# v and u of batches 1 to 7 in two halves of the array's rows and a place of z's ring, with two layers of batch 6 behind the last tile and another norm

### What is the reference?

```python
x = layernorm(x + gnn(x, adj))          # x (64, 128, 64), adj (64, 128, 128), f32; layernorm over the last axis, eps 1e-5

# gnn: for every pair (i, j) of the 128 nodes of a batch, H = 128
e_in = concatenate([innode, outnode], axis=-1)          # x of one node, x of the other: 128 features
node2edge = relu(e_in @ W_e1 + b_e1)
edge2edge = relu(node2edge @ W_e2 + b_e2)
out = einsum('bij,bijh->bjh', adj, edge2edge)
out = relu(out @ W_n1 + b_n1)
out = relu(out @ W_n2 + b_n2)
out = concatenate([x, out], axis=-1) @ W_out + b_out
```

### Which lines change?

The inputs of batches 1 to 7 are laid twice, on partitions 0 to 63 and 64 to 127 (`x_two`), and so are the two weights (`w_two_sb`). The product of v uses the first 64 rows of the array, the product of u the other 64. Both write to a place of z's ring in the order of tiles instead of `node_bank`, and three of the four parts come one or two tiles later. The bias of the first layer no longer is a row of ones: half of it is added to v and half to u as ScalarE saves them. `x_sb`, with its ones, is loaded by one transfer. Of batch 6, the first node layer runs at tile 10 of batch 7 and the other two behind the last tile, around the first layer of batch 7. The norm takes the reciprocal root on ScalarE and improves it on VectorE in two steps in place of three; its sums and roots have two buffers, and a group of two batches is scaled by one instruction.

```diff
-PE_VU, PE_ROWS = (8, 29, 52, 84), 21
+PE_VU, PE_ROWS = (8, 30, 54, 86), 21
...
+PE_SIX, ACT_SIX = 10, 6
...
-DVE_NORM = (29, 30, 30, 31, 31)
...
+DVE_NORM = (29, 30, 31, 31)
...
+        x_two = sb("x_two", [2 * F, B - 1, N])
+        w_two_sb = sb("w_two_sb", [2 * F, H + 1])
+        w_two, b_e1 = w_two_sb[:, 0:H], w_two_sb[:, H:H + 1]
+        half_b = sb("half_b", [H, 1])
...
-        total = sb("total", [N, 2])
+        total_of = sb("total", [N, 2, 2])
+        root_of = sb("root", [N, 2, 2])
...
+        def in_order(tile):
+
+            return tile + sum(after < tile for after in PE_VU)
+
+        def vu_order(part):
+            return PE_VU[part] + 1 + part
+
         def z_of(tile):
-            return z_ps[:, tile % Z_RING]
+            return z_ps[:, in_order(tile) % Z_RING]
+
+        def vu_ps(part):
+            slot = z_ps[:, vu_order(part) % Z_RING].rearrange("p j i -> p (j i)")
+            return slot.rearrange("p (s b n) -> p s b n", s=2, n=N)
...
+        def layer_done(g, layer):
+
+            order = [(h, k) for h in range(LAST) for k in range(3)]
+            order.insert(order.index((LAST - 1, 2)), (LAST, 0))
+            order += [(LAST, 1), (LAST, 2)]
+            return order.index((g, layer)) + 1
...
+                to = slice(some.start - 1, some.stop - 1)
+                sp.dma_start(x_two[:, to], x_twice[:, to]).then_inc(x_in[part], DMA)
...
                 if t == 5:
+                    sp.dma_start(w_two_sb[:], two_pack).then_inc(two_pack_in, DMA)
...
-                    sp.dma_start(x_sb[:, 0:1], x_ones[:, 0:1]).then_inc(x0_in, DMA)
+                    sp.dma_start(x_sb[:], x_ones).then_inc(x_ones_in, DMA)
...
-            nc.scalar.activation(root_in[:], root_in[:], ACT.Sqrt)
+            nc.scalar.activation(root_in[:], root_in[:], ACT.Abs_reciprocal_sqrt)
...
             def save_vu(part):
                 lo, hi = PARTS[part]
+                if part == 0:
+                    act.wait_ge(two_pack_in, DMA)
+                    nc.scalar.activation(half_b[:], b_e1, ACT.Copy, scale=0.5).then_inc(half_b_set, 1)
+                    act.wait_ge(half_b_set, 1)
                 act.wait_ge(vu_done, part + 2)
-                src = node_bank[:].rearrange("p (s b n) -> p s b n", s=2, b=2)[:, :, 0:hi - lo, :]
-                nc.scalar.activation(vu[:, part, :, 0:hi - lo, :], src, ACT.Copy).then_inc(vu_saved, 1)
+                nc.scalar.activation(vu[:, part, :, 0:hi - lo, :], vu_ps(part)[:, :, 0:hi - lo, :], ACT.Identity,
+                                     bias=half_b[:]).then_inc(vu_saved, 1)
...
-                act.wait_ge(node_mm, 3 * g + layer + 1)
+                act.wait_ge(node_mm, layer_done(g, layer))
...
-            def root(g):
+            def roots(g):
                 size = len(GROUPS[g])
-                act.wait_ge(node_mm, 3 * g + 3)
-                if g:
-                    act.wait_ge(norm_step, NORM * g)
+                total, root = total_of[:, g % 2], root_of[:, g % 2]
+                act.wait_ge(node_mm, layer_done(g, 2))
+                if g >= 2:
+                    act.wait_ge(norm_step, NORM * (g - 1))
                 for k in range(size):
                     ins = nc.scalar.activation(squares[:, k, :], dev_ps(g)[:, k * F:(k + 1) * F], ACT.Square,
                                                accum_out=total[:, k:k + 1])
                 ins.then_inc(squared, 1)
                 act.wait_ge(squared, g + 1)
                 act.wait_ge(eps_set, 1)
-                nc.scalar.activation(std2(g)[:, 0:size], total[:, 0:size], ACT.Sqrt, bias=quarter_eps[:],
-                                     scale=0.25 / F).then_inc(root_done, 1)
+                nc.scalar.activation(root[:, 0:size], total[:, 0:size], ACT.Abs_reciprocal_sqrt,
+                                     bias=four_eps[:], scale=4.0 / F).then_inc(root_done, 1)
...
-                    if b in ends and p in ACT_NODE:
+                    if b in ends and ends[b] < LAST - 1 and p in ACT_NODE:
                         node_relu(ends[b], ACT_NODE.index(p))
+                    if b == B - 1 and p == ACT_SIX:
+                        node_relu(LAST - 1, 0)
                     if b in ends and p == ACT_ROOT and ends[b] < LAST - 1:
-                        root(ends[b])
+                        roots(ends[b])
...
+            node_relu(LAST - 1, 1)
             node_relu(LAST, 0)
-            root(LAST - 1)
+            roots(LAST - 1)
             node_relu(LAST, 1)
-            root(LAST)
+            roots(LAST)
...
             def norm(g, step):
                 size = len(GROUPS[g])
+                total, root = total_of[:, g % 2], root_of[:, g % 2]
                 if step == 0:
                     dve.wait_ge(squared, g + 1)
-                    for k in range(size):
-                        ins = nc.vector.tensor_scalar(var4[:, k:k + 1], total[:, k:k + 1], 0.25 / F, 0.25 * LN_EPS,
-                                                      ALU.mult, ALU.add)
+                    ins = nc.vector.scalar_tensor_tensor(out=var4[:, 0:size], in0=total[:, 0:size], scalar=-4.0 / F,
+                                                         in1=less_eps[:, 0:size], op0=ALU.mult, op1=ALU.add)
                 if step == 1:
                     dve.wait_ge(root_done, g + 1)
-                    ins = nc.vector.reciprocal(inv2[:, 0:size], std2(g)[:, 0:size])
+                    dve.wait_ge(norm_step, NORM * g + 1)
+                    for k in range(size):
+                        ins = nc.vector.scalar_tensor_tensor(
+                            out=error[:, k:k + 1], in0=var4[:, k:k + 1], scalar=root[:, k:k + 1],
+                            in1=root[:, k:k + 1], op0=ALU.mult, op1=ALU.mult)
                 if step == 2:
                     dve.wait_ge(norm_step, NORM * g + 2)
-                    for k in range(size):
-                        ins = nc.vector.scalar_tensor_tensor(
-                            out=std[:, k:k + 1], in0=var4[:, k:k + 1], scalar=inv2[:, k:k + 1],
-                            in1=std2(g)[:, k:k + 1], op0=ALU.mult, op1=ALU.add)
+                    ins = nc.vector.scalar_tensor_tensor(
+                        out=rstd[:, 0:size], in0=error[:, 0:size], scalar=3.0, in1=root[:, 0:size],
+                        op0=ALU.add, op1=ALU.mult)
                 if step == 3:
                     dve.wait_ge(norm_step, NORM * g + 3)
-                    ins = nc.vector.reciprocal(rstd[:, 0:size], std[:, 0:size])
-                if step == 4:
-                    dve.wait_ge(norm_step, NORM * g + 4)
                     if g >= 2:
                         dve.wait_ge(stored[g % 2], DMA * (g // 2))
-                    for k in range(size):
-                        ins = nc.vector.tensor_scalar(y_out[:, g % 2, k, :], dev_ps(g)[:, k * F:(k + 1) * F],
-                                                      rstd[:, k:k + 1], None, ALU.mult)
+                    if size > 1:
+                        ins = nc.vector.tensor_tensor(
+                            y_out[:, g % 2, 0:size, :], dev_ps(g)[:, 0:size * F].rearrange("p (k f) -> p k f", k=size),
+                            rstd[:, 0:size].unsqueeze(2).to_broadcast([N, size, F]), op=ALU.mult)
+                    else:
+                        ins = nc.vector.tensor_scalar(y_out[:, g % 2, 0, :], dev_ps(g)[:, 0:F], rstd[:, 0:1], None,
+                                                      ALU.mult)
                 ins.then_inc(norm_step, 1)
...
-                    pe.wait_ge(first_saved, 1)
-                if part == 1:
-                    pe.wait_ge(rows_saved, 1)
-                if part > 1:
-                    pe.wait_ge(norm_step, NORM * (part - 1))
-                for side, w in enumerate((w_v, w_u)):
-                    ins = nc.tensor.matmul(node_bank[:, side * 2 * N:(side * 2 + hi - lo) * N], w,
-                                           flat(x_sb[:, lo:hi]), start=True, stop=True)
+                    pe.wait_ge(two_pack_in, DMA)
+                slot_free(vu_order(part), 1)
+                for side in range(2):
+                    half = slice(side * F, side * F + F)
+                    ins = nc.tensor.matmul(flat(vu_ps(part)[:, side, 0:hi - lo, :]), w_two[half],
+                                           flat(x_two[half, lo - 1:hi - 1]), start=True, stop=True)
                 ins.then_inc(vu_done, 1)
 
+            def slot_free(place, half):
+                before = place - Z_RING
+                for part in range(len(PARTS)):
+                    if vu_order(part) == before:
+                        pe.wait_ge(vu_saved, part + 1)
+                        return
+                pe.wait_ge(z_free, freed(before - sum(vu_order(part) < before for part in range(len(PARTS))), half))
+
             def bias_rows():
-                pe.wait_ge(vu_saved, 1)
+                pe.wait_ge(first_saved, 1)
...
                 if tile >= Z_RING:
-                    pe.wait_ge(z_free, freed(tile - Z_RING, half))
```

(45 more changed lines are left out.)

### What did one profiled run look like?

One profiled execution on the slowest core, in us unless ns is written; L12 is line 12 of the kernel. 1 busy time (PEld: TensorE's weight loads), 2 busy tenths in 40 slices (PEclk: granted clock), 3 DMA queues, 4 the chain that ended last, 5 costly groups with the idle time before them and its releaser, 6 DMA issues.

```text
span 245.9 us, 3895 instructions; the slowest of 8 cores (244.3 to 245.9 us)
## 1 busy us (share of the span) xinstructions
PE 239.5 (97%) x618; PEld 115.0 (47%) x618; DVE 235.5 (96%) x1318; ACT 233.6 (95%) x917; POOL 223.9 (91%) x77
## 2 busy tenths in 40 slices
PE   8999999999999999999999999999999999999982
PEld 7545444444444454544444445444444445444451
DVE  3999999999999989999999999999999999999993
ACT  3989999999999999999999999999999999999992
POOL 1999999999999999999999999999999999999200
PEclk9999999999999999999999999999999999999997
DMA  5999999999999999999999999989999999400000
GB/s 157 293 311 333 352 325 339 334 328 335 349 324 323 342 324 311 328 342 350 339 301 366 327 337 357 340 225 313 349 321 327 327 362 313 162 7 3 0 0 11
DMA packets 12763, 68.78 MB, mean 280 GB/s; under 512 B 2427, under 2 KB 3778, under 8 KB 5314
## 3 DMA queue, kind: packets, MB, share of 16 engines
q1 hardware_dynamic: 12738, 68.53, 84.4%
HBM read 68.26 MB, written 0.26 MB: 279 GB/s over the span
## 4 chain that ended last, share of the span: by engine, by line
PE 95%; DVE 2%; issue 1%; ACT 0%; ACTq 0%
PE z_ps L567 88%; PE z_ps L564 1%; PE node_bank L536 1%; PE z_ps L619 1%; DVE z_ps L470 1%; DVE prod L470 1%; PE node_bank L614 1%; PE node_bank L605 1%; PE node_bank L601 1%; PE node_bank L597 1%; PE node_bank L577 1%; PE node_bank L523 0%; ACT squares L386 0%; DVE y_out L500 0%; PE act_bank L601 0%
## 5 line engine op out<-in xcount | busy, mean ns | idle before, releaser
L567 PE MATMUL z_ps<-y_ring,edge_sb 128*128 128x512 f32 x506 | 221.1, 594 | 0.0
L300 POOL TENSOR_TENSOR y_ring<-vu 128x2048 f32<-128x2048 f32 x56 | 200.1, 3601 | 0.0
L470 DVE SCALAR_TENSOR_TENSOR prod<-z_ps,neg_b_e,adj_wide 128x256 f32<-128x256 f32 x392 | 168.7, 485 | 2.2 <-issue 1.8
L567 PEld LDWEIGHTS z_ps<-y_ring,edge_sb 128*128 128x128 f32 x506 | 96.0, 191 | 113.6 <-issue 99.5
L337 ACT ACTIVATE y_ring<-y_ring 128x2048 f32<-128x2048 f32 x62 | 122.6, 1978 | 1.1 <-POOL y_ring L300 0.7
L347 ACT ACTIVATE prod<-prod 128x128 f32<-128x128 f32 x392 | 109.4, 390 | 2.0 <-DVE z_ps L470 1.1
L347 ACT ACTIVATION_READ_ACCUMULATOR prod<-prod 128x1 f32 x392 | 84.3, 251 | 0.0
L470 DVE SCALAR_TENSOR_TENSOR z_ps<-z_ps,neg_b_e,adj_wide 128x128 f32<-128x128 f32 x240 | 75.6, 360 | 0.0
L470 DVE DVE_READ_ACCUMULATOR z_ps<-z_ps,neg_b_e,adj_wide 128x1 f32 x240 | 35.3, 147 | 0.0
L470 DVE DVE_READ_ACCUMULATOR prod<-z_ps,neg_b_e,adj_wide 128x1 f32 x392 | 34.6, 88 | 0.0
L300 POOL TENSOR_TENSOR y_ring<-first_vu 128x2048 f32<-128x2048 f32 x6 | 21.4, 3610 | 5.3 <-ACT first_vu L395 5.3
(11 more groups left out here) (72 smaller groups left out, 55.7 us busy)
## 6 DMA issues: line engine op xcount, KB each, us to landing
adj_wide<-adj_t SPq DMA_DIRECT2D x40, 1024.0 KB, 26.9
adj_wide<-adj_rows SPq DMA_DIRECT2D x18, 1024.0 KB, 27.4
adj_wide<-adj_first SPq DMA_DIRECT2D x12, 512.0 KB, 12.6
adj_nat<-adj_n SPq DMA_DIRECT2D x3, 128.0 KB, 27.6
x_sb<-x_ones SPq DMA_DIRECT2D x3, 65.0 KB
out<-y_out SPq DMA_DIRECT2D x3, 64.0 KB, 23.1
node_sb<-node_pack SPq DMA_DIRECT2D x1, 161.0 KB, 23.1
adj_nat<-adj_n SPq DMA_DIRECT2D x2, 64.0 KB, 22.9
```

What stands on the lines that cost most here:

```text
L300: nc.gpsimd.tensor_tensor(y, each_v, each_u, ALU.add).then_inc(y_sum, 1)
L470: ins = nc.vector.scalar_tensor_tensor(out=prod[:, tile % P_RING, n:last + 1, :] if paired(tile, n) else e, in0=e, scalar=neg_b_e2[:], in1 ...
L567: nc.tensor.matmul(rows(z), w_e2, rows(y), start=True, stop=True).then_inc(z_ready, 1)
```

### How fast was the old version?

| what | value |
|---|---|
| time, median of 3 runs | 247.78 us (247.65 to 248.28) |
| profiled execution, its own time | 247.68 us |
| its span, slowest core | 245.9 us |
| spans of the 8 cores | 244.3 to 245.9 us |
| granted TensorE clock, mean | 0.993 |
| busy PE, DVE, ACT, POOL | 239.5, 235.5, 233.6, 223.9 us |
| chain of work that ended last, PE's share | 95% |

### Did it help?

The edit cost 6.7% of the run time.

The changed kernel took 264.51 us (264.42 to 264.75) against 248.03 us on the same chip: 1.067 times the time before, 95% interval 1.064 to 1.070, so 16.5 us slower. A ratio here compares only executions in which neither half of the chip lagged behind, while a time is the median of all of them, so the two need not agree. The profiled execution's slowest core, core 1, has a span of 262.7 us where it had 245.9 us.

The account below looks back on a forecast made before the run. TensorE was taken to set the pace, VectorE hardly looser. A gain of 1.5 us in the loop and 0.1 us more behind the last tile gave -1.4 us, 247.8 to 246.4 us, expected between 245.3 and 247.8.

Parts of the forecast that it names:

- the shorter norm: VectorE in the loop: three norm instructions fewer for each pair of batches, estimated to free about 1 us.
- TensorE sets the pace: Whole kernel: TensorE bounds the time, with 95% of the chain that ended last its own; VectorE is hardly looser.
- 1.5 of 2.05 us: Loop: of 2.05 us leaving TensorE, 1.5 us is taken as gained, since ScalarE is full near the end.
- The products of v and u: TensorE's loop: weight passes side by side in two halves of the array's rows save 0.9 of 3.7 us.
- two layers: Batch 6's second and third layers move from TensorE's loop to behind the last z product, saving 1.15 us.
- The strongest way to be slower: z's ring: v and u take a place, four stalls of 0.9 us add 3.6, giving 250.3 us; chance of slower 0.07.
- The tail: Stretch behind the last tile: 0.1 us longer in sum.
- the last norm: Behind the last tile, batch 7: two multiplications replace three, 0.2 us less.
- hold up ScalarE's relu: Behind the last tile: batch 6's third layer, 0.75 us, stands behind L601 and delays ScalarE's next relu about 0.3 us.

### Why was the prediction wrong?

**The cause of the 16.5 us.** The new norm on VectorE reads two tensors from SBUF in one instruction, and such an instruction stands still while GpSimd's additions, which read SBUF too, follow one another. The three of them in the loop took 9.38, 4.98 and 5.13 us in the slowest core, 19.5 us in all, and each ended within 0.02 us of the end of GpSimd's run. Put alone into the kernel before, one column wide, the second tensor made it 266.5 us, 1.072 times as long. The kernel before has an instruction of the same kind with its second tensor in PSUM, and that took 0.2 us beside a busy GpSimd. With all norm steps reading one tensor from SBUF the changed kernel took 252.5 us, 247.8 at best, and no norm record was over 0.5 us. Where only the first step was mended, the wait moved to the second (16.6 us in eight records) and the kernel took 261.8 us. The Trainium skill, "SBUF — State Buffer", section "SBUF: two separate sides", says that VectorE and GpSimd share a port pair as an exclusive lock; a VectorE instruction with two SBUF inputs contends for it with a GpSimd instruction that reads SBUF, whichever starts first has it for the whole instruction, and the other blocks fully. The trace agrees that VectorE blocks, but the wait is not for one addition of 3.6 us: in 23 of the 24 places in the eight cores it lasted to the end of GpSimd's run, up to 9.4 us. In one place VectorE came in between two additions after 0.86 us, and its next instruction of this kind then waited 2.96 us. Why 19.5 us of waits cost 16.5 us here, and 19.8 us of them 18.7 us in the kernel before with the second tensor alone, was not separated.

**The step of the prediction that failed.** It counted the shorter norm as a gain of about 1 us for VectorE, since it has three instructions fewer for each pair of batches, and took the ones that stay or are new to cost no more than the old ones. The number of instructions was right and the price was not: one of them took up to 9.38 us where the old first step took 0.15. Where an operand lies was left out. Before, the norm's one instruction of this kind took its second tensor, the root, from PSUM, and its first step had numbers for constants. The diff moves the root to SBUF (`root_of`) and turns the constant into a tensor (`less_eps`); both lines stood there to be read, beside a GpSimd that is busy 10.00 of 10 us in every window from 60 to 220 us.

**That TensorE sets the pace was the other step.** The prediction took 1.5 of 2.05 us saved on TensorE as gained, because TensorE held 95% of the chain that ended last, and asked of VectorE only that it follow. The products of v and u did fall from 3.7 to 2.6 us, 1.1 where 0.9 was forecast, and two layers did leave the loop. Yet with all norm steps reading one tensor from SBUF, a core that waited for no transfer had a span of 244.6 us against 244.3 us before; the part with v and u alone gave a core like that 245.1 us. The groups of GpSimd in the first of these, first with the norm mended and then before, show one reason:

```profile
L323 POOL TENSOR_TENSOR y_ring<-vu 128x2048 f32<-128x2048 f32 x56 | 200.1, 3605 | 0.0
L323 POOL TENSOR_TENSOR y_ring<-first_vu 128x2048 f32<-128x2048 f32 x6 | 21.4, 3611 | 4.8 <-ACT first_vu L423 4.8
```

```profile
L300 POOL TENSOR_TENSOR y_ring<-vu 128x2048 f32<-128x2048 f32 x56 | 200.2, 3615 | 0.0
L300 POOL TENSOR_TENSOR y_ring<-first_vu 128x2048 f32<-128x2048 f32 x6 | 21.4, 3608 | 4.8 <-ACT first_vu L395 4.8
```

The 62 additions stand back to back with 0.0 us of idle time between them, 3.6 us for two tiles, 221.5 us in all, and in both kernels GpSimd is busy 18.9 us of the window from 210 to 240 us and ends its last addition at 228.3 us. VectorE is as full: 29.93 of 30 us from 60 to 90 us, 29.86 before, and the mended norm hardly relieves it, with 5.7 us of busy time against 6.0 before. What released TensorE's weight loads for z in that core of the mended kernel (us waited in all, times, longest):

```profile
PEld z_ps L609 <- DVE prod L502: 10.0, 41, 0.3
PEld z_ps L609 <- DVE z_ps L502: 8.8, 32, 0.6
PEld z_ps L609 <- ACT y_ring L364: 2.0, 7, 0.4
```

VectorE, by freeing places of z, released 73 of them, and ScalarE's relu of y only 7; before, it was 64 and 6. For most of the others (382) the profile shows no wait for another engine. So where TensorE waited for another engine it was mostly VectorE, and GpSimd had no slack either. That these two hold the loop is read from the rows; no run made them faster to test it, and none had a norm that was both short and free of the wait.

**The strongest way to be slower was the wrong one.** The prediction named four stalls of 0.9 us for a place of z's ring. With the v, u part alone the kernel did get slower, 1.016 times (1.006 to 1.025), but a core without waits for transfers had 245.1 us, within the 244.3 to 245.9 us of the kernel before, and the longest waits of matmuls of v and u for a place were 1.3 us in all, in the slowest core. What slows it in part is memory traffic: with nothing but the new inputs and their transfers added, the kernel took 1.008 times as long, the broadcasts of adj ran at 270 to 297 GB/s from 90 to 120 us instead of 312 to 335, and one core waited 7.7 us for them. With the same data taken from the old inputs the rate came back to 309 to 325 GB/s and the time did not (1.016 times). Why new inputs slow these reads, whether their place in DRAM or something else, and how the rest of the 1.6% splits between early waits for tiles and the ring place, stays open. In the changed kernel the rate is as low, 278 to 290 GB/s, where the kernel before with the second tensor alone, whose waits are as long, keeps 296 to 325. But there no core waited for the later rows of adj, and none over 2.0 us for transfers in all, so this is not the cause of its 16.5 us.

**The tail came out close by luck.** The forecast for the stretch behind the last tile was 0.1 us more: 0.2 us less for the last norm, and 0.3 us more because the third layer of batch 6, in front of the second of batch 7, would hold up ScalarE's relu. The norm did become 0.18 us shorter (1.23 to 1.05 us). The relu was not held up: in core 4, where TensorE kept its full clock (the product of the second layer took 0.49 us), it began 1.44 us after the start of the last tile's product, against 1.47 us before, and the norm ended 3.74 us after it, against 4.04 us. So at the same clock the tail is 0.3 us shorter. In the slowest core it grew by 0.3 us, because the granted clock fell from 1.00 to 0.50 before that product ended, which then took 0.80 us, and the product behind it 0.69 instead of 0.43 us. Why the clock fell earlier there was not tested.

### What carries over to other kernels?

When a small VectorE instruction moves an operand from PSUM to SBUF, or a constant becomes a tensor, count its SBUF tensors and look at GpSimd's idle time: 0.15 us of work became 9.4 us. Keep at most one SBUF tensor in such an instruction (a second tensor in PSUM did not count, 0.2 us, nor did numbers and values for each partition, with which the same norm steps took 0.15 to 0.27 us) wherever GpSimd runs without pauses. And before a saving on an engine at 97% busy is booked, look whether another engine is as full in the loop. New inputs of 0.5 MB can cost more than such a saving as well, in a kernel whose DMA engines are never idle (a busy share of 1.00 from 60 to 100 us).

### What did the runs show of the hardware?

- A VectorE instruction with two SBUF tensors waited through several GpSimd additions of 3.6 us each, up to 9.4 us for two columns, and up to 10.6 us for a pair with one column each. Nearly always it started only when GpSimd's run ended (23 of 24 places in the changed kernel); a gap of 0.19 us in GpSimd was enough to let a pair through.
- The profile counts this wait as VectorE's busy time, not as idle: DVE stands at 252.5 us, 96%, where only its mean duration (3,963 ns for two numbers) gives it away.
- Two inputs in DRAM more, 0.5 MB of 69, went with about a tenth less read rate in the later broadcasts, and without those inputs the rate came back though the bytes were the same. Two of the eight cores kept the full rate with them in one of the kernels, and the cause is open.
